# Groups of eight instead of four transposed tiles in the full attention layers of a four-layer kernel

### What is the reference?

```python
def _L2_cond_ref(x, attn_bias, mask, g_in, null_attn_bias, null_kv, Wq, Wkv, Wo, g_out):
    xn = layernorm(x, g_in)
    q = (xn @ Wq).reshape(b, n, H, DH).transpose(0, 2, 1, 3) * scale
    kv = xn @ Wkv
    k, v = (kv[..., :DH], kv[..., DH:])
    ...
    sim = jnp.einsum('bhid,bjd->bhij', q, k)
    ...
    sim = sim + bias
    sim = jnp.where(causal_mask, neg, sim)
    ...
    attn = jax.nn.softmax(sim, axis=-1)
    out = jnp.einsum('bhij,bjd->bhid', attn, v)
    out = out.transpose(0, 2, 1, 3).reshape(b, n, INNER)
    out = out @ Wo
    return layernorm(out, g_out)
...
x = x + _L0_cond_ref(...)
x = x + _L1_cond_ref(...)
x = x + _L2_cond_ref(...)
x = x + _L3_cond_ref(...)
```

### What does the change do?

In the full layers a group has up to eight tiles and lies in two PSUM banks; there are two such buffers where there were three of one bank. The 36 tiles of a head are cut at 4, 12, 20, 28 and 36, so the first group of a head has four tiles and the four others eight: five copies on ScalarE and five low parts on VectorE where there were nine of each. The weighing lags by one group instead of two, and the ring of fp16 groups in SBUF has three slots instead of six. The last layer (own=True) keeps groups of four and all its buffers.

```diff
--- before.py
+++ after.py
@@ -980,13 +980,16 @@
     out_in, w_hi, w_lo = split
     W, W_hi, W_lo = (keep["w"][n] for n in ("Wout", "Wout_hi", "Wout_lo"))
 
-    RING = 6
+    RING = 6 if own else 3
     key_tiles = key_tiles_of(own)
     RQ = len(key_tiles)
     order = order_of(own)
     TRI = sum(key_tiles)
-    GROUPS = TRI // 4
-    TURNS, SUMS = 3, 2 if own else 1
+
+    WIDE = 4 if own else 8
+    cuts = [0] + list(range(TRI % WIDE or WIDE, TRI + 1, WIDE))
+    GROUPS = len(cuts) - 1
+    TURNS, SUMS = (3, 2) if own else (2, 1)
 
     SPLIT_OUT = 3
     W_TILES = H * DH // P
@@ -1001,8 +1004,8 @@
 
             eng.wait_ge(q_stored[par], 16 * (RQ // 2) if cosine else 64 * (H // 4 - 1 + par))
     prob = [sb(f"prob_{n}", [P, TRI * P]) for n in range(2)]
-    pT_hi = [sb(f"pT_hi{n}", [P, ONE_BANK], F16) for n in range(RING)]
-    pT_lo = [sb(f"pT_lo{n}", [P, ONE_BANK], F16) for n in range(RING)]
+    pT_hi = [sb(f"pT_hi{n}", [P, WIDE * P], F16) for n in range(RING)]
+    pT_lo = [sb(f"pT_lo{n}", [P, WIDE * P], F16) for n in range(RING)]
     ext = [sb(f"ext{n}", [P, RQ]) for n in range(2)]
     rsum = [sb(f"rsum{n}", [P, RQ]) for n in range(3)]
     nexp = [sb(f"nexp{n}", [P, RQ]) for n in range(2)]
@@ -1015,7 +1018,7 @@
     o_null = sb("o_null", [P, RQ, DH])
     o_sb = [sb(f"o_sb{n}", [P, RQ, DH]) for n in range(2)]
     s_ps = [ps(f"s_ps{n}", [P, max(key_tiles[r] for r in order[n::2]) * P]) for n in range(2)]
-    t_ps = [ps(f"t_ps{n}", [P, ONE_BANK]) for n in range(TURNS)]
+    t_ps = [ps(f"t_ps{n}", [P, WIDE * P]) for n in range(TURNS)]
     o_ps = [ps(f"o_ps{n}", [P, RQ, DH]) for n in range(SUMS)]
     q_in = [sem(f"q_in{b}") for b in range(2)]
     (scored, row_added, exp_done, turned, hi_ready, lo_ready, pv_done, null_diff, null_exp,
@@ -1029,10 +1032,14 @@
 
     start = [sum(key_tiles[r] for r in order[:p]) for p in range(RQ + 1)]
     tiles = [(r, c) for r in order for c in range(key_tiles[r])]
-    done_after = [start[p + 1] // 4 for p in range(RQ)]
+    done_after = [sum(cut <= start[p + 1] for cut in cuts[1:]) for p in range(RQ)]
     first_of = [0] + done_after[:-1]
 
-    LAG = 2
+    LAG = 2 if own else 1
+
+    def group_of(s):
+
+        return sum(cut <= s for cut in cuts[1:])
 
     def g_slot(u, g):
 
@@ -1111,12 +1118,13 @@
 
                 wait(pe, exp_done, count(u, RQ, p + 1))
                 for s in range(start[p], start[p + 1]):
-                    g, j = divmod(s, 4)
+                    g = group_of(s)
+                    j = s - cuts[g]
                     bank = (GROUPS * u + g) % TURNS
                     if j == 0:
                         wait(pe, lo_ready, count(u, GROUPS, g + 1 - TURNS))
                     last = pe.transpose(t_ps[bank][:, j * P:(j + 1) * P], prob[u % 2][:, s * P:(s + 1) * P], ident[:, :])
-                    if j == 3:
+                    if s == cuts[g + 1] - 1:
                         last.then_inc(turned, 1)
                         if g >= LAG:
                             weigh(u, g - LAG)
@@ -1129,8 +1137,8 @@
                 if g == 0:
                     wait(pe, o_taken, count(u, 1, 1 - SUMS))
                 wait(pe, lo_ready, count(u, GROUPS, g + 1))
-                for j in range(4):
-                    r, c = tiles[4 * g + j]
+                for j in range(cuts[g + 1] - cuts[g]):
+                    r, c = tiles[cuts[g] + j]
                     key_tile = NT - key_tiles[r] + c if cosine else c
                     sums = o_ps[u % SUMS][:, r, :]
                     hi, lo = pT_hi[slot][:, j * P:(j + 1) * P], pT_lo[slot][:, j * P:(j + 1) * P]
@@ -1180,8 +1188,9 @@
                 slot, bank = g_slot(u, g), (GROUPS * u + g) % TURNS
                 wait(v, hi_ready, count(u, GROUPS, g + 1))
                 wait(v, pv_done, count(u, GROUPS, g + 1 - RING))
-                v.scalar_tensor_tensor(out=pT_lo[slot][:, :], in0=t_ps[bank][:, :], scalar=P_SCALE,
-                                       in1=pT_hi[slot][:, :], op0=ALU.mult, op1=ALU.subtract).then_inc(lo_ready, 1)
+                n = (cuts[g + 1] - cuts[g]) * P
+                v.scalar_tensor_tensor(out=pT_lo[slot][:, 0:n], in0=t_ps[bank][:, 0:n], scalar=P_SCALE,
+                                       in1=pT_hi[slot][:, 0:n], op0=ALU.mult, op1=ALU.subtract).then_inc(lo_ready, 1)
 
             def finish(u):
 
@@ -1222,7 +1231,8 @@
                 slot, bank = g_slot(u, g), (GROUPS * u + g) % TURNS
                 wait(a, turned, count(u, GROUPS, g + 1))
                 wait(a, pv_done, count(u, GROUPS, g + 1 - RING))
-                a.activation(pT_hi[slot][:, :], t_ps[bank][:, :], ACT.Copy, scale=P_SCALE).then_inc(hi_ready, 1)
+                n = (cuts[g + 1] - cuts[g]) * P
+                a.activation(pT_hi[slot][:, 0:n], t_ps[bank][:, 0:n], ACT.Copy, scale=P_SCALE).then_inc(hi_ready, 1)
 
             def finish(u):
```

### What does the profiler show before the change?

The page is one execution under the profiler, slowest core; times in us unless marked ns, Lnnn a source line. Parts: engine busy times, 40 slices in busy tenths (PEclk is TensorE's granted clock), DMA queues, the critical chain, the costliest instruction groups (busy, mean ns, idle before and its releaser), DMA issues. The chain is left out here.

```text
span 995.3 us, 21795 instructions; the slowest of 8 cores (980.4 to 995.3 us)
## 1 busy us (share of the span) xinstructions
PE 851.4 (86%) x8034; PEld 704.8 (71%) x8034; DVE 730.3 (73%) x1572; ACT 601.2 (60%) x1280; POOL 281.0 (28%) x568
## 2 busy tenths in 40 slices
PE   3876887699999998978997989999999987756995
PEld 3453556588888887957886458888888876545885
DVE  4333896589999995856676449899999959564994
ACT  2333675589999995333102249899999932435992
POOL 2600000123333331027400013455554425000551
PEclk9878997899999997989998979999999979876997
DMA  4002156914434320010004878788888310124650
GB/s 118 1 0 50 43 169 190 247 58 108 107 107 107 108 55 1 2 53 1 1 1 133 241 223 235 211 245 245 247 250 243 112 51 1 43 80 142 175 147 11
DMA packets 75818, 113.53 MB, mean 114 GB/s; under 512 B 11140, under 2 KB 53024, under 8 KB 75712
## 3 DMA queue, kind: packets, MB, share of 16 engines
q1 hardware_dynamic: 74672, 111.08, 39.6%
q10 hardware_dynamic: 1040, 1.05, 0.4%
HBM read 92.28 MB, written 18.26 MB: 111 GB/s over the span
## 5 line engine op out<-in xcount | busy, mean ns | idle before, releaser
L1174 DVE CUSTOM_DVE_ANT_0 L0a_prob<-L0a_s_ps,L_bias,NS 128x512 f32<-128x512 f32 (+7 forms) x128 | 101.9, 806 | 19.7 <-DMA L_bias<-table 10.2
L1118 PE MATMUL L0a_t_ps<-ident,L0a_prob 128*128 128x128 f32 x576 | 110.2, 288 | 3.6 <-ACT L0a_prob L1216 0.9
L1174 DVE CUSTOM_DVE_ANT_0 L2a_prob<-L2a_s_ps,L_bias,NS 128x512 f32<-128x512 f32 (+7 forms) x128 | 102.9, 806 | 13.5 <-PE L2a_s_ps L1106 8.9
L1118 PE MATMUL L2a_t_ps<-ident,L2a_prob 128*128 128x128 f32 x576 | 109.4, 286 | 3.4 <-ACT L2a_prob L1216 0.9
L1183 DVE SCALAR_TENSOR_TENSOR L0a_pT_lo<-L0a_t_ps,L0a_pT_hi 128x512 f16<-128x512 f32 x144 | 97.5, 689 | 12.9 <-ACT L0a_pT_hi L1225 12.6
L1183 DVE SCALAR_TENSOR_TENSOR L2a_pT_lo<-L2a_t_ps,L2a_pT_hi 128x512 f16<-128x512 f32 x144 | 96.1, 688 | 11.0 <-ACT L2a_pT_hi L1225 10.6
L1216 ACT ACTIVATE L2a_prob<-L2a_prob,L2a_ext 128x512 f32<-128x512 f32 (+7 forms) x128 | 98.9, 775 | 7.7 <-DVE L2a_ext L1174 7.4
L1216 ACT ACTIVATE L0a_prob<-L0a_prob,L0a_ext 128x512 f32<-128x512 f32 (+7 forms) x128 | 98.9, 775 | 6.7 <-DVE L0a_ext L1174 6.6
L1225 ACT ACTIVATE L0a_pT_hi<-L0a_t_ps 128x512 f16<-128x512 f32 x144 | 83.4, 590 | 24.3 <-PE L0a_t_ps L1118 22.5
L1225 ACT ACTIVATE L2a_pT_hi<-L2a_t_ps 128x512 f16<-128x512 f32 x144 | 83.3, 590 | 13.5 <-PE L2a_t_ps L1118 11.9
L1104 PE MATMUL L0a_s_ps<-K,L_first_q 128*128 128x512 f32 x192 | 77.7, 405 | 13.3 <-DMA L_first_q<-qT 9.1
(11 more groups left out here) (464 smaller groups left out, 2533.9 us busy)
## 6 DMA issues: line engine op xcount, KB each, us to landing
L_bias<-table SPq DMA_DIRECT2D x32, 512.0 KB, 5.6
L_first_q<-qT SPq DMA_DIRECT2D x28, 512.0 KB, 4.9
qT<-O SPq DMA_DIRECT2D x10, 1024.0 KB, 5.1
L_bias<-in_fside_16xSxS SPq DMA_DIRECT2D x16, 512.0 KB, 7.6
L_first_q<-qT SPq DMA_DIRECT2D x28, 256.0 KB, 6.1
L_bias<-in_fside_16xSxS SPq DMA_DIRECT2D x16, 448.0 KB, 6.7
qT<-O SPq DMA_DIRECT2D x28, 256.0 KB, 3.9
L_bias<-in_fside_16xSxS SPq DMA_DIRECT2D x16, 384.0 KB, 9.0
```

The source lines that it names most:

```text
L1118: last = pe.transpose(t_ps[bank][:, j * P:(j + 1) * P], prob[u % 2][:, s * P:(s + 1) * P], ident[:, :])
L1174: v.tensor_tensor_reduce(out=prob[par][:, at:at + n], in0=s_ps[p % 2][:, 0:n], in1=src, scale=1.0 if cosine else -1.0, scalar=NS[:, u, r:r ...
```

### How long did it take before?

| | |
|---|---|
| median of 3 runs | 1003.33 us |
| the three runs | 993.49, 1032.09, 1003.33 us |
| span of the profiled execution (slowest core) | 995.3 us |
| spans of the eight cores | 980.4 to 995.3 us |
| TensorE, VectorE, ScalarE, GpSimd busy | 86%, 73%, 60%, 28% of the span |
| transposes of L0 and of L2 (L1118) | 110.2 and 109.4 us busy, 576 each |
| high parts of L0 and of L2 (L1225) | 83.4 and 83.3 us busy, 144 each |
| low parts of L0 and of L2 (L1183) | 97.5 and 96.1 us busy, 144 each |

### Did it help?

Run time went up by 6.3%.

The changed kernel takes 1064.5 us in the median of six runs, the kernel before 1001.69 us in the median of six. The ratio is 1.063, 95% interval 1.0571 to 1.069: slower by 6.3%. The profiled execution has 1060.16 us and a span of 1058.2 us on its slowest core. The medians are over all runs; the ratios leave disturbed runs out. In every later comparison the kernel before ran again on the same chip (994.86 and 994.56 us in the median), and the ratio is to those runs.

What follows compares the result with a forecast made beforehand. The prediction took no single engine as the bound of the full layers, but hand-overs between VectorE, ScalarE and TensorE. Added waits, net of savings, gave 32 x 1.9 = 61 us on about 999: 1060 us, range 1022 to 1088.

Steps and rivals of the forecast that it cites:

- No single engine bounds the full attention layers.: L0 and L2: VectorE busy 37.0 of 40 us, ScalarE 36.5, TensorE with hardly a gap, handing blocks to each other.
- From the last transpose of a group to its low part it was 1.28 us and becomes 2.3.: Added latency per group in the full layers: 0.59 + 0.69 = 1.28 us before, 1.03 + 1.28 = 2.3 after.
- The first wait: End of a head: TensorE has too little work to fill 2.3 us and stands still for 0.7 us.
- The second wait: Sixth and seventh block: TensorE needs the eight-tile group one tile into the seventh block and waits another 1 us.
- That frees 0.6 us of ScalarE and 0.4 of VectorE per head.: Saving in the full layers from removing four copies and four low parts per head, at most 20 us in all.
- the 20 us that I put against the loss: Upper limit of the whole saving from four fewer copies and four fewer low parts in each head.
- 32 x 1.9 = 61 us.: Total growth over the 32 heads of L0 and L2, on a base of about 999 us.
- 2.0 us or so: Growth of one head in the full layers from the three engines' lists laid out by durations, net of wide-instruction savings.
- The way to the other side: Engines drift apart, waits fall into idle time, VectorE's saving gives 16 us, for 985 us; faster by over 2% 0.06.

### Why was the prediction right, and what was off in it?

The prediction said 1060 us, slower, and the kernel takes 1064.5, 6.3% above the kernel before (interval 5.7 to 6.9%).

The main cause, as it said: a group of eight tiles comes back to TensorE too late for a lag of one group. TensorE has only about 1.5 us of other work before it needs the low part (a weighing, a short block of scores, four transposes), and the low part comes 2.3 us after the copy of the group could begin. Five heads of the first layer show 12.7 us of TensorE waiting in front of the weighing, 2.5 us a head, where the kernel before had none, and a head went from 12.81 to 15.15 us. With the lag put back to two groups and the groups left at eight the kernel took 1020.68 us and 13.52 us a head, 2.9% above the kernel before in the same series (994.56 us), so the lag with its late low part is 1.63 of the 2.34 us. (That run also moves the read-out of the sums and the masks of the bias to other places in their lists, which the longer lag needs; what these moves do alone was not tried.) With only the copies and low parts cut in two, so that by their durations a group was done some 0.4 us sooner, it was 1046.29 us (5.6% above) and 14.50 us a head. With both it was 1009.67 us (1.4% above) and 13.03 us a head. The two PSUM buffers cannot hold the changed kernel back: the low part that frees a buffer is the one that the weighing just ahead of the transposes has already waited for. The last 0.22 us a head in the first layer, 0.42 in the third, are not settled. In the run with both edits no transpose waits for a buffer, and VectorE waits 1.0 us a head for scores, against 0.4 before the change; the moved read-out is a candidate that was not tried alone.

Point by point:

- "No single engine bounds the full attention layers." Held: after the change VectorE and ScalarE are idle for 22% of a stretch of the first layer and TensorE for 16%, so none of them became the limit.
- "From the last transpose of a group to its low part it was 1.28 us and becomes 2.3." Held. The wide copy took 1.015 us and the wide low part 1.225; in one head of the first layer the copy began at 306.28 us and TensorE went on at 308.62, 2.34 us later.
- The first wait, at the end of a head: TensorE was to fill the 2.3 us with a weighing of eight tiles, a short block of scores and four transposes, and to stand still for "0.7 us". The place was right and the size low: 1.15 us. I had 1.59 us of work in between, and TensorE did it in 1.46 us (0.74 of weighing, 0.25 of scores, 0.47 of transposes); and from the last weight load of the group's transposes (ended at 306.01 us) to the start of the copy it took 0.27 us, which I had left out.
- The second wait, "another 1 us", one tile into the seventh block, for a group whose copy stands behind an exponential in ScalarE's list. Right in place and again low in size: in that head the copy began at 301.48 us, right behind the exponential of the three-tile block, and TensorE stood for 1.39 us until 303.79.
- "That frees 0.6 us of ScalarE and 0.4 of VectorE per head." This is the step that failed. The change takes four copies and four low parts out of a head, and the prediction took two narrow instructions as twice the duration of one. In the trace two copies back to back last 1.06 us, not 1.18, as the end of one overlaps the start of the next, and the wide one 1.015. The durations of the copies and of the low parts, summed over both layers, did fall by 18.1 and 14.8 us, near what was predicted, but a part of that, two thirds of it on ScalarE, was overlap with a neighbour. Busy time over the whole kernel fell by 5.9 us on ScalarE and 9.1 on VectorE, 0.18 and 0.28 us a head. So there was a gain of at most 6 to 9 us to be had, 30 to 45% of the 20 us that I put against the loss, and the head grew by 2.34 us and not by 1.9.
- "32 x 1.9 = 61 us." The prediction's own two waits are 0.7 + 1 = 1.7 us, less what the wide instructions save; the "2.0 us or so" came from a layout by hand that it does not show, and the product uses 1.9. The measured waits are 1.15 + 1.39 = 2.54 us for a growth of 2.34. The product fits the 62.9 us of the spans because the errors cancel, which is luck: the heads grew by 2.34 us, but not all 32 did, since TensorE waits for a transfer of the queries between the second and the third head of the first layer, and the sum over both layers is 65 us.
- The way to the other side, that the waits would fall into idle time: they did not, since every engine's list is in order and the wait stands ahead of the scores that the other two live on.

The Trainium skill, page Perfetto Trace Analysis, section Optimizing Scalar/DVE Operations, says both things that met here. Grouping into larger operations can raise throughput if the engine is saturated; and "If Scalar/Vector aren't saturated, but are causing bubbles on other engines, breaking up instructions may allow work to be completed sooner." By this, the trace agrees with the second: in these layers ScalarE was busy for 36.5 of 40 us before the change, close to full but not the limit, and the run that broke the wide instructions up again gained 0.65 us a head. The same section puts ScalarE's overhead for an access to PSUM at some 51 ns; the pair against the wide copy shows 1.06 - 1.015 = 0.045 us.

How the reasons could have gone wrong: I laid out the other orders of this pipeline by the same hand method, and it failed for two of them. With the group of four last I expected 1040 us and measured 1112.11; with the old kernel's lag alone cut to one group, about 1035 and 1106.54. In the first, two copies stood behind the next head's exponential, TensorE stood for 2.63 us a head, and in most heads the clock fell; in the second the single buffer of sums became a wait of 1.5 us a head, and in the third layer the clock was about 0.81 for the first six heads.

### What carries over to other kernels?

When a hand-over between engines is made coarser, work out two things before the saved fixed costs: how long after the last producer step the whole unit is ready, and how much other work the consumer's in-order list has before it needs it. A lag kept the same in tiles covers less once the unit takes longer to pass. If the unit must be large, keep the lag in units, or pass it in pieces, and take the saving from back-to-back pairs in the trace, not from twice the duration of one instruction.

### What did the runs show of the hardware?

- A 1024-wide copy from two PSUM banks on ScalarE takes 1.015 us, a 512-wide one 0.590 us alone and two back to back 1.06. On VectorE the low part takes 1.225 us at 1024 and 0.689 at 512, and two in a row 1.29 to 1.39.
- The longest stand of TensorE does not tell by itself whether the granted clock falls. In the changed kernel, with two waits of 1.15 and 1.39 us a head, it stays at 1.00 from 210 us to the end of the first layer and in all of the third. With the group of four last, TensorE stood for 2.63 us in every head; after one of these stands the granted clock went to 0.50 (1.2 GHz) in the windows from 320 to 322 us, with TensorE busy, and the head took 17.5 us; after the stand in the head before, it stayed at 1.00, and that head took 15.9. In the kernel before with the lag cut to one group the granted clock was about 0.81 in the first six heads of the third layer, steadily and not by turns, where no stand was longer than 1.57 us, and 1.00 from 250 to 330 us of the first layer, with much the same waits. The Trainium skill, page TensorE: Matmul & The Clock Gate, Part 1 (The HAM clock gate), has the array's clock at 1.2 GHz when TensorE has been idle and at 2.4 when it is busy; by this, the trace agrees in the head of 17.5 us, with 0.50 granted after the stand and 1.00 again at 323 to 324 us, and the head of 15.9 us had the same stand with no fall.
- A list that is in order on one engine reaches far: with the reciprocal on VectorE moved by four blocks, VectorE waited 4.9 us a head for the masks of GpSimd in the layer that has them (19.7 us a head), where the layer that has none took 13.52. With the masks moved ahead of the division both layers took 13.52.
